# Values projected behind each half's scores, copied ahead of the exponentials, and heads 4 and 5 scaled by one operation

## The chip, the cores and the metric

One Trainium2 chip, all 8 of its cores; each core runs the same program on its own image. The metric is the device time of one execution in microseconds, on the slowest core.

## The reference, cut to what matters

A batch of 8 images of 16 x 16 positions and 96 channels goes through four blocks: a spectral filter with an MLP, a convolution with scans and an MLP, causal attention with a binarized feed-forward part, and causal attention with a mixture of four experts. The change is in the two attentions alone (`L2_attn` and `L3_attn`; they differ in the weights and in a bias behind the projection):

```python
t = _to_tokens(x)                                  # 256 tokens x 96 channels for each image
t = t + _L2_attn_ref(_ln_t(t), ...)
...
t = t + _L3_attn_ref(_ln_t(t), ...)
...
qkv = x @ w_attn                                   # 96 x 288
q, k, v = jnp.split(qkv, 3, axis=-1)               # 6 heads of 16
att = jnp.einsum('bqhd,bkhd->bhqk', q, k) * scale
att = jnp.where(causal[None, None], att, jnp.finfo(att.dtype).min)
att = jax.nn.softmax(att, axis=-1)
out = jnp.einsum('bhqk,bkhd->bqhd', att, v).reshape(b, t, c)
return out @ w_proj
```

## The kernel before, in words

Each core holds one image: 256 tokens as two halves of 128 on the partitions (`X`, 128 x 2 x 96). All weights come in by DMA in the first third of the program; from then on everything stays on the chip. The order of the work on each engine is written out by hand, with one semaphore for each kind of result, and an instruction that waits holds up all that stands behind it on its engine. PSUM has 8 banks of 512 fp32 columns, which the stages reuse by a written plan.

One attention (`attention(a, l)` on TensorE from L557, `attention_act` on ScalarE from L888, `attention_dve` on VectorE from L1181; a = 0 and 1) goes like this. The norm's mean is taken into the weights and its factor `rstd` is applied later, so the tokens are turned raw.

- TensorE turns the two halves of `X` (L566) and spreads `rstd` over a row (L574); ScalarE and VectorE copy them to `raw_t` and `r_wide`. For each half TensorE projects the queries and keys of heads 0 to 3 (L581), in strips of 32 rows for each head, and VectorE scales them into `qk_t` (L1188, 128 x 256, `qk_ready`).
- TensorE makes the scores of heads 0 to 3 in two parts (L603): part 0 is the first 128 queries against the first 128 keys, behind the first `qk_ready`; part 1 is the other queries against all 256 keys, behind the second. Four heads in four 32-row strips are issued together, each matmul in two passes. The causal mask was put into the score banks before, by a product with the identity (L555). Behind the scores come the values of both halves into bank 3 (L593, `v_filled`), then queries and keys of heads 4 and 5 as one product of 128 output rows by 256 columns (L588, `qkb_filled`), then the masks of heads 4 and 5, and behind `qkb_ready` their scores.
- VectorE takes the maxima, two operations for each head (L1206, `nmax_ready`). Behind head 1 it scales the queries and keys of heads 4 and 5, in two operations of 64 x 256 (L1199), the second of which moves the keys from rows 64 to 127 of the bank to rows 0 to 63. Then come the maxima of heads 2 to 5, and later the copies of the turned probabilities.
- ScalarE takes the exponentials, two operations for each head with a sum (L917, `exp_ready`). Ahead of head 2 it copies the values of the first half into `v_sb` (L907, two operations, scaled by `rstd`), behind head 5 those of the second (`v_ready`), and then the turned probabilities of head 4.
- TensorE turns the probabilities head by head (L627), and behind head 5 multiplies them by the values (L636), turns the reciprocals of the sums (L645), and goes on to the second unit, the output projection (L681) and the next norm.

GpSimd makes `rstd` and widens the reciprocals. SyncE only issues the loads at the start and the two stores at the end.

The lines on ScalarE that set the order there:

```python
                for h in range(NH):
                    if h == VALUES_BEFORE:          # 2
                        copy_values(0)
                    act.wait_ge(nmax_ready, NH * a + h + 1)
                    ...
                copy_values(1)
```

Of the kernel before, what the change touches and what calls it, by code (L numbers as in the profile page):

```python
# [17 lines left out]
ALU = mybir.AluOpType  # L18
# [4 lines left out]
HH, WW, C = 16, 16, 96  # L23
P = 128
TOK = HH * WW
# [94 lines left out]
def build_program(nc):  # L120
# [6 lines left out]
    with ctx:  # L127
# [146 lines left out]

        column = lambda j: image[:, :, j:j + 2 * PAIRS - 1:2]

        HALF_BANKS, QK_BANK, V_BANK = (0, 1), 2, 3
        RAW_TURN, CENTRE_BANKS = 2, (7, 6)
        R_SPOTS = ((3, half(0)), (2, half(2)))
        SCORE_BANKS = PROBS_TURN = (4, 5, 6, 7, 0, 1)  # L280
        AV_BANK, REC_BANK, PROJ_BANK = 2, 7, 4
        EARLY_RESIDUAL = (3, 4)
        SCALED_BEHIND, VALUES_BEFORE = 1, 2
        DFT_BANK, SPEC_BANK, SPEC_TURN, IDFT_BANK = 6, 1, 4, 2
        MLP_TURN, MLP_UP, MLP_DOWN = (5, 4), 5, 0
        MIX_BANK, WOUT_BANK, SIGN_BANK, RAW_BANK, SUMS_BANK = 6, 0, 5, 2, 7
# [53 lines left out]
        def _(pe):  # L340
# [211 lines left out]
            def masks(first, last):  # L552

                for h in range(first, last):
                    mm(psum[:, SCORE_BANKS[h], 0:BLOCKS], ident_b[:, :], mask_b[:, :], start=True, stop=False)  # L555

            def attention(a, l):  # L557
# [27 lines left out]
                def queries_keys_b():  # L585

                    pe.wait_ge(r_copied, HALVES * (a + 1))
                    ins = mm(psum[:, QK_BANK, 0:TOK], w[:, 2 * n:2 * n + 2 * nb], raw_t[:, :], start=True, stop=True)  # L588
                    ins.then_inc(qkb_filled, 1)

                def new_values():
                    for t in range(HALVES):
                        ins = mm(psum[:, V_BANK, C * t:C * t + C], raw_t[:, half(t)], w[:, QKV_W - C:QKV_W],  # L593
                                 start=True, stop=True)
                    ins.then_inc(v_filled, 1)

                def scores(u, part_of):

# [55 lines left out]
                for t in range(HALVES):  # L654
                    pe.wait_ge(qk_ready, HALVES * a + t + 1)
                    scores(0, t)
                new_values()
                queries_keys_b()
                masks(UNITS[0][1], NH)
                pe.wait_ge(qkb_ready, 2 * (a + 1))  # L660
                for t in range(HALVES):
                    scores(1, t)

# [2 lines left out]
                for h in range(NH):  # L666
                    turn_probs(h)
                    if h in EARLY_RESIDUAL:
# [1 line left out]
                        pe.wait_ge(probs_dve, len(PROBS_DVE) * a + t + 1)  # L670
                        pe.wait_ge(x_updated, HALVES * ((UP_F2 if a else UP_L1) - 1) + t + 1)
                        mm(psum[:, PROJ_BANK + t, 0:C], ident, X[:, t, :], start=True, stop=False)
                pe.wait_ge(v_ready, HALVES * (a + 1))
                probs_copied(UNITS[0][1])
                values(0)
                turn_recs()
# [117 lines left out]
        def _(act):  # L794
# [93 lines left out]
            def attention_act(a, l):  # L888
                load_table(ACT.Exp)
                act.wait_ge(turn_filled, turn_no(l, 0))  # L890
                nc.scalar.activation(raw_t[:, half(0)], psum[0:C, RAW_TURN, half(0)], ACT.Copy).then_inc(turned_act, 1)
                for t, (bank, cols) in enumerate(R_SPOTS):
                    act.wait_ge(r_filled, HALVES * a + t + 1)
                    nc.scalar.activation(r_wide[:, half(t)], psum[:, bank, cols], ACT.Copy, scale=HD ** -0.25
                                         ).then_inc(r_copied, 1)

                def copy_probs(h):

                    act.wait_ge(probs_turned, NH * a + h + 1)
                    nc.scalar.activation(probs_t[:, h, :], psum[:, PROBS_TURN[h], 0:BLOCKS], ACT.Copy).then_inc(probs_act, 1)  # L900

                def copy_values(t):

                    act.wait_ge(v_filled, a + 1)
                    act.wait_ge(v_zero, 1)
                    for u, (h0, n) in enumerate(UNITS):
                        ins = nc.scalar.activation(v_sb[:, t, h0:h0 + n, HD * u:HD * u + HD], fresh[:, t, h0:h0 + n, :],  # L907
                                                   ACT.Copy, scale=rstd[:, l, t:t + 1])
                    ins.then_inc(v_ready, 1)

                fresh = psum[:, V_BANK, 0:HALVES * C].rearrange("p (t h d) -> p t h d", t=HALVES, h=NH)
                for h in range(NH):
                    if h == VALUES_BEFORE:
                        copy_values(0)
                    act.wait_ge(nmax_ready, NH * a + h + 1)
                    for t, cols in enumerate(QUERY_COLS):
                        ins = nc.scalar.activation(probs[:, h, cols], psum[:, SCORE_BANKS[h], cols], ACT.Exp,  # L917
                                                   bias=nmax[:, t, h:h + 1], accum_out=prob_sums[:, t, h:h + 1])
                    ins.then_inc(exp_ready, 1)
                copy_values(1)  # L920
                for h in PROBS_ACT:
                    copy_probs(h)
                act.wait_ge(rec_filled, a + 1)
                nc.scalar.activation(rec_t[:, :], psum[:, REC_BANK, 0:TOK], ACT.Copy).then_inc(rec_turned, 1)
                load_table(ACT.Gelu)
# [38 lines left out]
        def _(dve):  # L964
# [216 lines left out]
            def attention_dve(a, l):  # L1181
# [11 lines left out]
                def scale_b():  # L1193

                    n = UNITS[1][1] * STRIP
                    dve.wait_ge(qkb_filled, a + 1)
                    for j in range(2):
                        rows = slice(n * j, n * j + n)
                        nc.vector.tensor_tensor(qk_t[0:n, 1, j, :], psum[rows, QK_BANK, 0:TOK], r_wide[rows, :], ALU.mult  # L1199
                                                ).then_inc(qkb_ready, 1)  # L1200

                def maxima(h):

# [350 lines left out]
```

## Time and profile before

| | us |
|---|---|
| runs of the kernel before | 97.17, 97.56, 100.71 (median 97.56) |
| the profiled execution's own time | 96.95 |
| its span on the slowest core, core 1 | 95.2 |
| spans of all cores | 94.5 to 95.2 |
| busy: TensorE, its weight loads, VectorE, ScalarE, GpSimd | 82.9, 58.7, 61.0, 43.9, 25.5 |

The span is the time from the first to the last instruction of a core; 1.75 us of the execution lie around it. In the rows, PE is TensorE, PEld its weight loads, DVE VectorE, ACT ScalarE, POOL GpSimd. The end of a matmul is modelled; the next instruction often starts before the end of the one ahead of it, so distances are taken from start to start, or from an end to the start of what waited for it.

### The profile page before, as it was taken

The numbers are of one execution on the slowest core, as the hardware profiler recorded it, in microseconds if no ns is written. First come the engines' busy times: TensorE is split into PE (matmuls) and PEld (weight loads), VectorE is DVE, ScalarE is ACT, GpSimd is POOL, SyncE is SP. The second block draws the span as 40 slices with busy tenths as digits, with TensorE's granted clock in tenths as the row PEclk, the third lists the DMA queues.
The fourth block names the chain that finished last, engine by engine and source line by source line (L and its number), as shares of the span: only waits on it lengthen the run. The fifth ranks groups of instructions, "written<-read, shape, count | busy, mean of one in ns | idle before, by whom it ended". The sixth has DMA issues, their size and how long they took to land.

```text
span 95.2 us, 1739 instructions; the slowest of 8 cores (94.5 to 95.2 us)
## 1 busy us (share of the span) xinstructions
PE 82.9 (87%) x604; PEld 58.7 (62%) x604; DVE 61.0 (64%) x210; ACT 43.9 (46%) x135; POOL 25.5 (27%) x56
## 2 busy tenths in 40 slices
PE   5939989999999998999789889799697896899990
PEld 2335546769379883876466458363564644899990
DVE  3349594685784568544898376838469946495751
ACT  4327431115521032582599560346429958396410
POOL 7145499450730044040002040000600113043000
PEclk9999999999999999999999999999999999999999
DMA  1979999996000000000000000000000000000001
GB/s 37 127 233 263 261 354 390 390 298 261 19 3 0 0 0 0 7 0 0 0 3 0 7 0 0 0 0 0 3 3 7 0 0 0 0 0 0 0 7 41
DMA packets 2052, 6.46 MB, mean 68 GB/s; under 512 B 490, under 2 KB 755, under 8 KB 1915
## 3 DMA queue, kind: packets, MB, share of 16 engines
q1 hardware_dynamic: 2025, 6.34, 22.1%
q8 instruction: 5, 0.08, 0.4%
q14 instruction: 4, 0.03, 0.1%
q10 hardware_dynamic: 18, 0.01, 0.0%
HBM read 6.25 MB, written 0.10 MB: 67 GB/s over the span
## 4 chain that ended last, share of the span: by engine, by line
PE 54%; ACT 16%; DVE 12%; DMA 9%; issue 3%; SPq 2%; POOL 2%; DVEq 0%; POOLq 0%; ACTq 0%
ACT probs L917 10%; DMA pack_w_sb<-pack_w 9%; PE psum L784 6%; PE psum L517 4%; PE psum L775 4%; PE psum L396 3%; PE psum L404 3%; ACT L812 3%; PE psum L636 2%; PE psum L346 2%; PE psum L603 2%; PE psum L435 2%; DVE normed L983 2%; PE psum L532 2%; PE psum L494 2%
## 5 line engine op out<-in xcount | busy, mean ns | idle before, releaser
L1371 POOL TENSOR_TENSOR rstd<-moments,exponent 128x1 f32<-128x1 f32 x18 | 9.9, 559 | 35.0 <-DVE moments L1177 14.4
L346 PE MATMUL psum<-warm 128*64 128x512 bf16 x37 | 11.7, 430 | 1.0 <-POOL warm L1382 1.0
L917 ACT ACTIVATE probs<-psum,nmax 128x128 f32<-128x128 f32 (+1 forms) x24 | 9.8, 429 | 4.2 <-DVE nmax L1206 4.2
L346 PEld LDWEIGHTS psum<-warm 128*64 128x64 bf16 x37 | 3.8, 121 | 6.5 <-issue 3.7
L1206 DVE TENSOR_REDUCE nmax<-psum 128x1 f32<-128x128 f32 (+1 forms) x24 | 6.7, 350 | 1.6 <-PE psum L603 1.6
L812 ACT ACT_TABLE_LOAD x5 | 6.4, 1283 | 1.5 <-PEq L1549 1.4
L627 PE MATMUL psum<-ident,probs 128*128 128x128 f32 x36 | 5.9, 288 | 0.8 <-ACT probs L917 0.5
L784 PEld LDWEIGHTS psum<-pack_l_sb,hidden 128*128 128x128 f32 x48 | 5.8, 192 | 0.2
L1406 POOL TENSOR_TENSOR by_im<-pack_w_sb,spectrum_im 96x576 f32<-96x576 f32 (+1 forms) x4 | 5.0, 1256 | 3.2 <-DMA pack_w_sb<-pack_w 1.6
L784 PE MATMUL psum<-pack_l_sb,hidden 128*128 128x96 f32 x48 | 5.8, 273 | 0.0
L1440 POOL COPY rec_wide<-rec 128x64 f32<-128x64 f32 (+1 forms) x6 | 1.4, 254 | 16.3 <-DVE rec L1219 16.3
L603 PE MATMUL psum<-qk_t 32*128 32x128 f32 (+1 forms) x48 | 4.2, 365 | 1.6 <-DVE qk_t L1199 1.3
L627 PEld LDWEIGHTS psum<-ident,probs 128*128 128x128 f32 x36 | 3.8, 140 | 2.8 <-ACT probs L917 1.9
L1213 DVE COPY probs_t<-psum 128x384 f32<-128x384 f32 x10 | 5.1, 542 | 0.6 <-PE psum L627 0.6
L917 ACT ACTIVATION_READ_ACCUMULATOR probs<-psum,nmax 128x1 f32 x24 | 5.1, 214 | 0.0
L1048 DVE TENSOR_TENSOR by_re<-pack_w_sb,psum 104x576 f32<-104x576 f32 (+1 forms) x5 | 4.2, 869 | 1.2 <-DMA pack_w_sb<-pack_w 1.1
L960 ACT ACTIVATE hidden<-psum,pack_l_sb 128x256 f32<-128x256 f32 x9 | 3.9, 471 | 2.2 <-PE psum L775 2.2
L775 PE MATMUL psum<-normed_t,pack_l_sb 96*128 96x256 f32 x18 | 4.5, 387 | 0.0
L517 PE MATMUL psum<-tap_w,pieces 97*128 97x192 f32 x24 | 4.2, 330 | 0.0
L603 PEld LDWEIGHTS psum<-qk_t 32*128 32x128 f32 x48 | 2.3, 183 | 3.0 <-DVE qk_t L1199 2.1
L517 PEld LDWEIGHTS psum<-tap_w,pieces 97*128 97x128 f32 x24 | 3.9, 190 | 0.4 <-issue 0.4
L935 ACT ACTIVATE qh<-qy,qscale 128x128 f32<-128x128 f32 (+1 forms) x4 | 1.7, 457 | 4.1 <-DVE qscale L1248 4.1
(221 smaller groups left out, 183.5 us busy)
## 6 DMA issues: line engine op xcount, KB each, us to landing
pack_l_sb<-pack_l SPq DMA_DIRECT2D x1, 1898.0 KB, 17.5
pack_l_sb<-pack_l SPq DMA_DIRECT2D x1, 837.5 KB, 10.9
pack_w_sb<-pack_w SPq DMA_DIRECT2D x3, 234.0 KB
pack_l_sb<-pack_l SPq DMA_DIRECT2D x1, 674.5 KB, 12.9
pack_w_sb<-pack_w SPq DMA_DIRECT2D x1, 468.0 KB
pack_l_sb<-pack_l SPq DMA_DIRECT2D x1, 385.0 KB, 9.2
pack_m_sb<-pack_m SPq DMA_DIRECT2D x1, 337.5 KB, 9.2
pack_dft_sb<-pack_dft SPq DMA_DIRECT2D x1, 295.0 KB, 4.9
```

The costliest lines, as they stand in the source:

```text
L346: mm(psum[0:WARM, bank, :], warm[:, :], warm[:, :].unsqueeze(1).broadcast_to([P, 512 // WARM, WARM]), start=True, stop=True)
L517: ins = mm(psum[:, PIECE_BANKS[k], 0:INNER], pieces[:, k, dy:dy + HH, :].rearrange("p y x -> p (y x)"), tap_w[:, k, dy, :], start=(dy == 0 ...
L603: ins = mm(psum[:, SCORE_BANKS[h], cols], qk_t[rows, u, 0, half(part_of)], qk_t[rows, u, 1, moving], start=False, stop=(part_of > 0))
L627: ins = nc.tensor.transpose(psum[:, PROBS_TURN[h], half(n)], probs[:, h, half(n)], ident)
L775: mm(psum[:, eup_bank(n), 0:TOK], e_w1[:, e, half(k)], normed_t[:, :], start=True, stop=True).then_inc(eup_filled, 1)
L784: ins = mm(psum[:, edown_bank(e, t), 0:C], hidden[:, e, k, half(t)], e_w2[:, e, k, :], start=(k == 0), stop=(k == HT - 1))
L812: nc.scalar.activation(idle[:, 1:2], idle[:, 0:1], f)
L917: ins = nc.scalar.activation(probs[:, h, cols], psum[:, SCORE_BANKS[h], cols], ACT.Exp, bias=nmax[:, t, h:h + 1], accum_out=prob_sums[:, t ...
L1206: ins = nc.vector.tensor_reduce(nmax[:, t, h:h + 1], psum[:, SCORE_BANKS[h], cols], AX.X, ALU.max, negate=True)
L1213: nc.vector.tensor_copy(probs_t[:, h, :], psum[:, PROBS_TURN[h], 0:BLOCKS]).then_inc(probs_dve, 1)
L1371: nc.gpsimd.tensor_tensor(rstd[:, l, t:t + 1], moments[:, l, t, 1:2], exponent[:, t:t + 1], ALU.pow).then_inc(rstd_ready, 1)
L1406: nc.gpsimd.tensor_tensor(by_im[:, rows, :], weights[0:C], spectrum_im[:, :].unsqueeze(1).broadcast_to(shape), ALU.mult).then_inc(by_im_po ...
```

## The change

On TensorE the values of each half are projected directly behind that half's part of the scores, the first half into bank 3 as before, the second into bank 0 (which held the first half's queries and keys and later takes the scores of head 4). Each half has its own signal. Because of bank 0, TensorE now waits for both value copies ahead of the masks of heads 4 and 5; the wait for them ahead of the products with the values goes. Queries and keys of heads 4 and 5 become two products of 64 output rows by 256 columns, side by side in one bank, so that VectorE scales both in one operation of 64 x 512. On ScalarE both value copies stand ahead of the exponentials.

```diff
--- before.py
+++ after.py
@@ -274,13 +274,13 @@
 
         column = lambda j: image[:, :, j:j + 2 * PAIRS - 1:2]
 
-        HALF_BANKS, QK_BANK, V_BANK = (0, 1), 2, 3
+        HALF_BANKS, QK_BANK, V_BANKS = (0, 1), 2, (3, 0)
         RAW_TURN, CENTRE_BANKS = 2, (7, 6)
         R_SPOTS = ((3, half(0)), (2, half(2)))
         SCORE_BANKS = PROBS_TURN = (4, 5, 6, 7, 0, 1)
         AV_BANK, REC_BANK, PROJ_BANK = 2, 7, 4
         EARLY_RESIDUAL = (3, 4)
-        SCALED_BEHIND, VALUES_BEFORE = 1, 2
+        SCALED_BEHIND = 1
         DFT_BANK, SPEC_BANK, SPEC_TURN, IDFT_BANK = 6, 1, 4, 2
         MLP_TURN, MLP_UP, MLP_DOWN = (5, 4), 5, 0
         MIX_BANK, WOUT_BANK, SIGN_BANK, RAW_BANK, SUMS_BANK = 6, 0, 5, 2, 7
@@ -585,14 +585,15 @@
                 def queries_keys_b():
 
                     pe.wait_ge(r_copied, HALVES * (a + 1))
-                    ins = mm(psum[:, QK_BANK, 0:TOK], w[:, 2 * n:2 * n + 2 * nb], raw_t[:, :], start=True, stop=True)
+                    for j in range(2):
+                        ins = mm(psum[0:nb, QK_BANK, TOK * j:TOK * j + TOK], w[:, 2 * n + nb * j:2 * n + nb * j + nb], raw_t[:, :],
+                                 start=True, stop=True)
                     ins.then_inc(qkb_filled, 1)
 
-                def new_values():
-                    for t in range(HALVES):
-                        ins = mm(psum[:, V_BANK, C * t:C * t + C], raw_t[:, half(t)], w[:, QKV_W - C:QKV_W],
-                                 start=True, stop=True)
-                    ins.then_inc(v_filled, 1)
+                def new_values(t):
+
+                    mm(psum[:, V_BANKS[t], 0:C], raw_t[:, half(t)], w[:, QKV_W - C:QKV_W], start=True, stop=True
+                       ).then_inc(v_filled, 1)
 
                 def scores(u, part_of):
 
@@ -654,10 +655,11 @@
                 for t in range(HALVES):
                     pe.wait_ge(qk_ready, HALVES * a + t + 1)
                     scores(0, t)
-                new_values()
+                    new_values(t)
                 queries_keys_b()
+                pe.wait_ge(v_ready, HALVES * (a + 1))
                 masks(UNITS[0][1], NH)
-                pe.wait_ge(qkb_ready, 2 * (a + 1))
+                pe.wait_ge(qkb_ready, a + 1)
                 for t in range(HALVES):
                     scores(1, t)
 
@@ -670,7 +672,6 @@
                         pe.wait_ge(probs_dve, len(PROBS_DVE) * a + t + 1)
                         pe.wait_ge(x_updated, HALVES * ((UP_F2 if a else UP_L1) - 1) + t + 1)
                         mm(psum[:, PROJ_BANK + t, 0:C], ident, X[:, t, :], start=True, stop=False)
-                pe.wait_ge(v_ready, HALVES * (a + 1))
                 probs_copied(UNITS[0][1])
                 values(0)
                 turn_recs()
@@ -901,23 +902,22 @@
 
                 def copy_values(t):
 
-                    act.wait_ge(v_filled, a + 1)
+                    act.wait_ge(v_filled, HALVES * a + t + 1)
                     act.wait_ge(v_zero, 1)
+                    fresh = psum[:, V_BANKS[t], 0:C].rearrange("p (h d) -> p h d", h=NH)
                     for u, (h0, n) in enumerate(UNITS):
-                        ins = nc.scalar.activation(v_sb[:, t, h0:h0 + n, HD * u:HD * u + HD], fresh[:, t, h0:h0 + n, :],
+                        ins = nc.scalar.activation(v_sb[:, t, h0:h0 + n, HD * u:HD * u + HD], fresh[:, h0:h0 + n, :],
                                                    ACT.Copy, scale=rstd[:, l, t:t + 1])
                     ins.then_inc(v_ready, 1)
 
-                fresh = psum[:, V_BANK, 0:HALVES * C].rearrange("p (t h d) -> p t h d", t=HALVES, h=NH)
+                for t in range(HALVES):
+                    copy_values(t)
                 for h in range(NH):
-                    if h == VALUES_BEFORE:
-                        copy_values(0)
                     act.wait_ge(nmax_ready, NH * a + h + 1)
                     for t, cols in enumerate(QUERY_COLS):
                         ins = nc.scalar.activation(probs[:, h, cols], psum[:, SCORE_BANKS[h], cols], ACT.Exp,
                                                    bias=nmax[:, t, h:h + 1], accum_out=prob_sums[:, t, h:h + 1])
                     ins.then_inc(exp_ready, 1)
-                copy_values(1)
                 for h in PROBS_ACT:
                     copy_probs(h)
                 act.wait_ge(rec_filled, a + 1)
@@ -1194,10 +1194,9 @@
 
                     n = UNITS[1][1] * STRIP
                     dve.wait_ge(qkb_filled, a + 1)
-                    for j in range(2):
-                        rows = slice(n * j, n * j + n)
-                        nc.vector.tensor_tensor(qk_t[0:n, 1, j, :], psum[rows, QK_BANK, 0:TOK], r_wide[rows, :], ALU.mult
-                                                ).then_inc(qkb_ready, 1)
+                    nc.vector.tensor_tensor(qk_t[0:n, 1, :, :], psum[0:n, QK_BANK, :].rearrange("p (j m) -> p j m", j=2),
+                                            r_wide[0:n, :].unsqueeze(1).broadcast_to([n, 2, TOK]), ALU.mult
+                                            ).then_inc(qkb_ready, 1)
 
                 def maxima(h):
```

## Rows read from the trace of the kernel before

**Rows 1.** The page of the profile: its head, and the chain's shares by engine.

```profile
span 95.2 us, 1739 instructions; the slowest of 8 cores (94.5 to 95.2 us)
PE 54%; ACT 16%; DVE 12%; DMA 9%; issue 3%; SPq 2%; POOL 2%; DVEq 0%; POOLq 0%; ACTq 0%
```

**Rows 2.** Chain of waits, first attention: start us, us, what.

```profile
45.60 0.61 DVE nmax L1206 x2
...
47.96 0.39 ACT v_sb L907 x2
48.35 3.25 ACT probs L917 x15
...
51.64 0.55 PE psum L627 x3
```

**Rows 3.** Timeline of ScalarE, first attention: start us, us, engine, line, operation.

```profile
46.24 0.37 ACT L917 ACTIVATE probs<-psum,nmax 128x128 f32<-128x128 f32 x1 [2.11 <-DVE nmax L1206]
...
47.84 0.33 ACT L907 ACTIVATE v_sb<-psum,rstd 128x64 f32<-128x64 f32 x1
...
48.24 0.37 ACT L917 ACTIVATE probs<-psum,nmax 128x128 f32<-128x128 f32 x1
...
51.63 0.34 ACT L907 ACTIVATE v_sb<-psum,rstd 128x32 f32<-128x32 f32 x1
```

**Rows 4.** Timeline of VectorE, first attention, from the scaling on.

```profile
46.67 0.42 DVE L1199 TENSOR_TENSOR qk_t<-psum,r_wide 64x256 f32<-64x256 f32 x1
47.12 0.43 DVE L1199 TENSOR_TENSOR qk_t<-psum,r_wide 64x256 f32<-64x256 f32 x1
47.58 0.29 DVE L1206 TENSOR_REDUCE nmax<-psum 128x1 f32<-128x128 f32 x1
47.79 0.41 DVE L1206 TENSOR_REDUCE nmax<-psum 128x1 f32<-128x256 f32 x1
```

**Rows 5.** Timeline of TensorE, first attention (idle before <- releaser).

```profile
44.40 0.29 PE L603 MATMUL psum<-qk_t 32*128 32x128 f32 x4
44.85 0.50 PE L603 MATMUL psum<-qk_t 32*128 32x256 f32 x4 [0.15 <-DVE qk_t L1188]
45.17 0.39 PE L603 MATMUL psum<-qk_t 32*128 32x256 f32 x4
45.49 0.35 PE L593 MATMUL psum<-pack_l_sb,raw_t 96*128 96x96 f32 x1
45.68 0.39 PE L593 MATMUL psum<-pack_l_sb,raw_t 96*128 96x96 f32 x2
46.01 0.41 PE L588 MATMUL psum<-raw_t,pack_l_sb 96*128 96x256 f32 x1
46.26 0.38 PE L588 MATMUL psum<-raw_t,pack_l_sb 96*128 96x256 f32 x1
46.47 0.49 PE L555 MATMUL psum<-mask_b,ident_b 128*128 128x384 bf16 x2
47.60 0.92 PE L603 MATMUL psum<-qk_t 32*128 32x128 f32 x8 [0.64 <-DVE qk_t L1199]
```

**Rows 6.** Timeline of TensorE, second attention, where the score parts meet.

```profile
69.34 0.29 PE L603 MATMUL psum<-qk_t 32*128 32x128 f32 x4
69.54 0.50 PE L603 MATMUL psum<-qk_t 32*128 32x256 f32 x4
```

**Rows 7.** VectorE's groups by shape: count, busy us, mean ns of one, idle before.

```profile
L1188 DVE TENSOR_TENSOR qk_t<-psum,r_wide 128x256 f32<-128x256 f32 x4 | 1.7, 424 | 1.2 <-ACT r_wide L894 0.6 <-PE psum L581 0.6
L1048 DVE TENSOR_TENSOR by_re<-pack_w_sb,psum 104x576 f32<-104x576 f32 x4 | 2.8, 747 | 0.0
```

**Rows 8.** Timeline of TensorE, first attention, behind the last exponential.

```profile
51.91 0.27 PE L627 MATMUL psum<-ident,probs 128*128 128x128 f32 x1
52.12 0.42 PE L636 MATMUL psum<-probs_t,v_sb 128*32 128x256 f32 x4
```

**Rows 9.** Busy time by stretch: PE, PEld, DVE, ACT, POOL, granted clock, DMA, GB/s.

```profile
45.60:48.30 2.70, 2.06 (x16) 1.35 (x16) 2.64 (x9) 2.06 (x11) 0.00 (x0) 1.00 0.01 3
```

## The prediction

> **What bounds the kernel now.** I read the summary and the chain of waits first. The span is 95.2 us, and TensorE, ScalarE and VectorE all stand on the chain with 12% and more; the 9% of DMA are loads at the start [rows 1], and in the stretch of the first attention its share is 0.01 [rows 9]. So each engine's place must be found in the two attentions, the only stages that the change touches. There the chain runs in one order [rows 2]: the maxima of head 0 (VectorE, from 45.60), then ScalarE almost without a break: exponentials of heads 0 and 1, the first half's value copy (47.96, 0.39), exponentials of heads 2 to 5 (to 51.60). Then TensorE turns head 5's probabilities and multiplies by the values. From there to the end of the stage everything hangs on the last exponential, and every later stage hangs on this one, so what the last exponential gains or loses is what the program gains or loses. The second attention repeats the pattern.
>
> The chain names one engine, and the next view is there to see how close the others are. On ScalarE [rows 3], two heads take 1.60 (46.24 to 47.84), the copy 0.40 (47.84 to 48.24), and ScalarE had idled 2.11 before its first exponential. On VectorE [rows 4], the second maximum of head 2 ends at 47.79 + 0.41 = 48.20. From a maximum's end to an exponential's start 0.04 goes by, so head 2's exponential could not have begun before 48.24 even with no copy ahead of it. It began at 48.24. The reader is to see that two paths end there together: the copy on ScalarE, and on VectorE the scaling of heads 4 and 5 (L1199, two operations, 46.67 to 47.55) that stands between the maxima of heads 1 and 2. Taking the copy away alone would give nothing; the VectorE path has to become shorter too.
>
> **The change part by part.** No DMA is issued or moved, nothing on SP's or POOL's queue changes, and the granted clock is 1.00 in the stretches concerned [rows 9].
>
> *1. The value copies move ahead of the exponentials.* Removed from the middle: 0.40 per attention. Removed behind the exponentials: the other half's copy. That one ended at 51.63 + 0.34 = 51.97 [rows 3], and the product that reads it began at 52.12 [rows 8]; the last transpose ahead of that product started at 51.91 and the product 0.20 later, which part 2 finds to be the plain price of a 128-column pass and a change of shape. So TensorE did not wait for that copy, and its removal gives 0. Added in front: four operations. The first two fall wholly into the 2.11 of idle time. The last two wait for the second half's projection, whose second pass starts at 45.68 + d (d: the delay of part 2) and is over 0.28 later (0.39 for two passes 0.11 apart); with 0.03 for the signal (heads 4, 5: 46.26 + 0.38 = 46.64, VectorE starts at 46.67) they start at 45.99 + d and take 0.40, so the first exponential starts at 46.39 + d, against 46.24. Overhang 0.15 beyond d. By ScalarE alone head 2 could then start at 46.39 + 1.60 = 47.99 + d.
>
> *2. The first half's projection goes between the two parts of the scores.* TensorE now runs one projection (two passes) where it ran straight on. Its price is read from the same engine [rows 5]. From the last score pass (45.17, the last of four 0.02 later) to the first projection pass (45.49) are 0.30; a pass of 256 columns takes 0.21 (46.26 to 46.47), so the change from 32-row tiles to the whole array costs 0.09. The first pass takes 0.19 (45.49 to 45.68), later ones 0.11 each (45.68 to 46.01 for three). Behind a part of 128 columns the projection so starts 0.11 + 0.09 = 0.20 after the last score pass, its second pass 0.19 later, and the next score pass 0.20 after that (0.11 and a change back): 0.59 in all. In the first attention: 44.42 + 0.59 = 45.01 against 44.85 (there TensorE had idled 0.15 for the second queries and keys, which covers a part): d = 0.16. In the second [rows 6]: 69.36 + 0.59 = 69.95 against 69.54, with almost no idle to hide in: d = 0.41. Bounds: with no price for changing shape, 0.11 + 0.19 + 0.11 = 0.41 in place of 0.59, so d is 0 and 0.23; with 0.30 for each change including its pass (the largest such gap in the rows), 0.79, so 0.36 and 0.61. I take the middle: it is the row of this very pair of shapes, though the change back is not shown by itself.
>
> The Trainium skill, "TensorEngine Tiling (Array Packing)", Key Properties, says that going from one tiling mode to another drains TensorE. That speaks against an insertion between two groups of 32-row tiles: two more such changes in each attention. The trace agrees by the 0.09 above. By the rule the sum holds four such drains more than before, without it 0.34 us less than I forecast.
>
> *3. Queries and keys of heads 4 and 5 as two products instead of one.* Each runs over the same 256 columns, so the half-filled output saves nothing: two passes of 0.21 more. Behind the scores stood four projection passes and two of these; now stand two and four. By rows 5 the last pass moves from 46.26 to 45.68 + 0.11 + 0.25 + 0.21 + 0.21 = 46.46 + d, so by 0.20 + d. VectorE was already waiting for just this pass (0.03 behind its end), so its scaling starts at 46.87 + d instead of 46.67.
>
> *4. One scaling of 64 x 512 instead of two of 64 x 256.* Before: 46.67 to 47.58, where the next maximum starts, 0.91. After: 256 elements take 0.424 and 576 take 0.747 [rows 7], 1.01 ns per element more, so 512 take 0.68. The next maximum starts between 0.01 before and 0.03 behind its end; I take its end. Bounds 0.67 and 0.75 (a whole 576-element operation). Head 2's maxima then start at 46.87 + 0.68 = 47.55 + d against 47.58: 0.03 earlier, plus d. The extra products take back what the joined scaling gives.
>
> The Trainium skill, "VectorE: DVE Perf Modes", Two Vector instructions with no wait between them, says that an instruction whose input starts in another group of 32 partitions than the last one read is held until all earlier ones have ended. The trace agrees: the second scaling, on the upper rows, starts 0.03 behind the end of the first (46.67 + 0.42, then 47.12), and the maximum behind it likewise. By it the joined scaling loses that gap, 0.02 us less per attention than I sum.
>
> *5. The new wait.* TensorE waits for both copies before the masks of heads 4 and 5. Behind it stand their scores, then the transposes. The copies end at 45.99 + 0.40 + 0.1 (an operation's record runs on by about that where the next one starts) = 46.5 + d, the last product of part 3 lets go at 46.46 + 0.21 = 46.67 + d, so the wait costs 0. Behind the masks (0.49) the scores wait for the scaling anyway, as before (0.64 idle) [rows 5], now until 47.55 + d; so the copies may end 0.5 us later than this (at 47.06 + d) before the wait costs anything.
>
> **The sum.** Head 2's exponential starts at the later of 47.99 + d (ScalarE) and 48.24 - 0.03 + d = 48.21 + d (VectorE). So the 0.40 taken out of ScalarE's row becomes 0.15 of overhang and 0.22 of waiting, with 0.03 left, and d comes on top: +0.13 in the first attention, +0.38 in the second, 0.5 us together. From the last exponential on, all is shifted alike. The profiled execution, 96.95 us, becomes 97.45. It lies 0.61 under the median of the runs (97.17, 97.56 and 100.71; median 97.56). The two runs that agree have a mean of 97.37; with 0.5 that is 97.9, and this is my time: a loss of half a per cent, inside the 2% that a measurement of this kernel can tell from no change.
>
> **The rivals.**
> - *ScalarE sets the pace after all.* If the scaling isn't held up by the second product (the two products run closer than rows 5 say), head 2 starts at 47.99 + d, 0.25 earlier than before, plus d: -0.09 and +0.16, together +0.1: 97.5. For it: the two paths were level before. Against: VectorE's scaling already waited for that product.
> - *The projection hides as well.* With d at its lower bounds (0 and 0.23) and ScalarE setting the pace: -0.25 and -0.02, together -0.3: 97.1. For it: 0.15 of idle on TensorE in the first attention. Against: no such idle in the second.
> - *Slower: the changes of shape are dear.* Place: TensorE between the two parts of the scores. Price: d of 0.36 and 0.61, and the scaling at 0.75, 0.07 more twice: 0.97 + 0.14 - 0.06, about 1.05 us: 98.4. It decides wherever d is over 0.3. To pass 2% (1.95 us) each insertion would have to cost about 1 us, for which no row speaks.
> - *The change doesn't do what it says*: the copies don't finish in the idle time and the new wait holds heads 4 and 5. It decides only if the copies end over 0.5 us later than worked out, and then first eats the time in which heads 2 and 3 still run (1.60). Nothing in the rows makes a copy that late; one us beyond all that in each attention would give 99.9.
>
> **How the numbers follow.** Forecast 0.60; ScalarE's pace 0.18; projection hidden too 0.10; dear changes 0.10; held heads 0.02. The sum's own bounds, -0.3 to +1.05, on 97.37 give 97.1 to 98.4; repeated runs differ by 0.4, so I widen to 96.8 to 98.7. Faster by over 2% needs a gain of twice the whole copy in each attention: 0.02. Slower by over 2%: 0.03. Within: 0.95.
>
> **What would show it.** Right: the second part of the scores starts later behind the first by some 0.15 and 0.4; the first maximum moves by as much; the joined scaling takes 0.68 and starts 0.2 later behind the first maximum than the first scaling did; ScalarE idles about 0.2 just before head 2's exponentials, released by VectorE; TensorE shows no idle time before the masks of heads 4 and 5 put down to ScalarE. Wrong: ScalarE runs from head 0 to head 5 without a gap (the first two rivals), the score parts lie over 0.3 further apart in the first attention (dear changes), or a wait of TensorE for the copies.

## The result and the profile after

| | before | after |
|---|---|---|
| median of the runs, us | 97.44 | 98.12 |
| ratio, 95% interval | | 1.0085 [1.006, 1.011] |
| the profiled execution, us | 96.95 | 98.29 |
| its span on the slowest core, us | 95.2 (core 1) | 96.6 (core 3) |

By the ratio the change costs 0.8 us, between 0.6 and 1.1: less than 2%, and clearly above zero. (Two of the seven runs of the kernel before, 98.83 and 100.71, were in a slower state of the chip; the ratio leaves them out, the medians do not, and those lie 0.7 apart.) In a later comparison the same changed kernel stood at 1.005 [1.003, 1.007] (below). The forecast was a loss of 0.5 us and 97.9.

The slowest core's chain of waits through the first attention (start us, us, what):

```profile
45.01 0.43 PE psum L604 x8
45.45 0.39 PE psum L595 x2
45.84 0.64 PE psum L604 x8
46.48 0.39 PE psum L595 x2
46.87 1.02 PE psum L589 x4
...
47.92 0.68 DVE qk_t L1197
48.60 0.54 DVE nmax L1205 x2
...
49.16 3.36 ACT probs L918 x16
...
52.56 0.55 PE psum L628 x3
```

Against [rows 2] the reader is to see what has left the chain and what has come in. The maxima of head 0, the exponentials of heads 0 and 1 and the first half's value copy (two operations) are gone from it; in their place stand the first half's projection (45.45) between the two score parts, the second half's, the two products of heads 4 and 5 and the joined scaling. Only from head 2 on (49.16) does ScalarE set the pace. So head 2's exponential is where the paths meet, and VectorE's path is the later one.

How TensorE's part of it comes about is in its timeline, the first attention (to 48.66) and then the two score parts of the second (from 70.27):

```profile
45.16 0.29 PE L604 MATMUL psum<-qk_t 32*128 32x128 f32 x4
45.38 0.35 PE L595 MATMUL psum<-pack_l_sb,raw_t 96*128 96x96 f32 x1
45.56 0.28 PE L595 MATMUL psum<-pack_l_sb,raw_t 96*128 96x96 f32 x1
45.77 0.50 PE L604 MATMUL psum<-qk_t 32*128 32x256 f32 x4
46.09 0.39 PE L604 MATMUL psum<-qk_t 32*128 32x256 f32 x4
46.41 0.35 PE L595 MATMUL psum<-pack_l_sb,raw_t 96*128 96x96 f32 x1
46.60 0.28 PE L595 MATMUL psum<-pack_l_sb,raw_t 96*128 96x96 f32 x1
46.80 0.43 PE L589 MATMUL psum<-raw_t,pack_l_sb 96*64 96x256 f32 x1
47.07 0.38 PE L589 MATMUL psum<-raw_t,pack_l_sb 96*64 96x256 f32 x1
...
47.50 0.38 PE L589 MATMUL psum<-raw_t,pack_l_sb 96*64 96x256 f32 x1
47.81 0.34 PE L555 MATMUL psum<-mask_b,ident_b 128*128 128x384 bf16 x1
...
48.66 0.37 PE L604 MATMUL psum<-qk_t 32*128 32x128 f32 x1 [0.34 <-DVE qk_t L1197]
...
70.27 0.29 PE L604 MATMUL psum<-qk_t 32*128 32x128 f32 x4
...
70.88 0.50 PE L604 MATMUL psum<-qk_t 32*128 32x256 f32 x4
```

From the second passes of part 0 to part 1 are 0.61 in both attentions, where it was 0.45 and 0.20 [rows 5, 6]: d, the delay that the forecast's part 2 is about, is 0.16 and 0.41 (0.17 and 0.41 as medians over the cores). Then a step that the forecast did not have: behind the projection (46.60) the products with 64 output rows start 0.20 later (46.80), not 0.11, and the masks stand 0.31 behind the last of them (47.50 to 47.81), not 0.22.

VectorE, first attention:

```profile
46.50 0.29 DVE L1205 TENSOR_REDUCE nmax<-psum 128x1 f32<-128x128 f32 x1 [0.95 <-PE psum L604]
...
47.92 0.68 DVE L1197 TENSOR_TENSOR qk_t<-psum,r_wide 64x512 f32<-64x512 f32 x1 [0.27 <-PE psum L589]
48.53 0.27 DVE L1205 TENSOR_REDUCE nmax<-psum 128x1 f32<-128x128 f32 x1
48.73 0.41 DVE L1205 TENSOR_REDUCE nmax<-psum 128x1 f32<-128x256 f32 x1
```

The joined scaling takes 0.68, but it starts 1.42 behind the first maximum (1.10 before), held by the products for 0.27. The next maximum starts 0.07 before the scaling's end, where it started 0.03 behind the end of the second scaling before [rows 4]. ScalarE, first attention:

```profile
45.88 0.32 ACT L909 ACTIVATE v_sb<-psum,rstd 128x64 f32<-128x64 f32 x1 [0.99 <-PE psum L595]
...
46.91 0.32 ACT L909 ACTIVATE v_sb<-psum,rstd 128x64 f32<-128x64 f32 x1 [0.54 <-PE psum L595]
...
47.30 0.37 ACT L918 ACTIVATE probs<-psum,nmax 128x128 f32<-128x128 f32 x1
...
48.79 0.23 ACT L918 ACTIVATION_READ_ACCUMULATOR probs<-psum,nmax 128x1 f32 x1
49.16 0.37 ACT L918 ACTIVATE probs<-psum,nmax 128x128 f32<-128x128 f32 x1
```

Four copies fill the former idle time, the first exponential comes right behind them, and ahead of head 2 ScalarE stands still: its next instruction could have started 0.09 behind the start of the last one at 48.79, as elsewhere in its row, and starts 0.37 behind it. That is 0.28 of new waiting, for the maximum that ends at 48.73 + 0.41 = 49.14.

What lies behind the attentions did not change: from the product with the values to the next attention's first scaling 16.52 before and 16.53 after, from the second such product to the end of the span 18.44 and 18.43. The stretch ahead of the first attention, in which nothing was changed, differs from core to core and from execution to execution. Its end, the first scaling, comes at 43.25 before and 43.57 after (medians over the cores), and in the ten other profiled executions of this study, whose kernels share that stretch, between 43.16 and 43.56. So the two spans must not be compared as they stand: of the 1.4 us between the slowest cores (95.2 and 96.6), some 0.75 lie ahead of the first scaling (43.60 on core 1 before, 44.36 on core 3 after), and only 0.6 in the attentions.

All kernels of this study in one table, for the first and the second attention: us from the start of VectorE's scaling of the first half's queries and keys (L1188 before), medians over the eight cores of the profiled execution.

| kernel | score part 1 | scaling of heads 4, 5 | head 2's exponential | last exponential's end | product with values |
|---|---|---|---|---|---|
| before | 1.24, 0.89 | 3.07, 2.72 | 4.63, 4.29 | 7.96, 7.61 | 8.49, 8.14 |
| after | 1.41, 1.30 | 3.56, 3.46 | 4.81, 4.70 | 8.14, 8.03 | 8.67, 8.56 |
| after, again | 1.41, 1.30 | 3.57, 3.45 | 4.81, 4.70 | 8.14, 8.03 | 8.67, 8.56 |
| e1 | 1.24, 0.90 | 3.39, 3.05 | 4.64, 4.29 | 7.97, 7.62 | 8.50, 8.15 |
| e2 | 1.41, 1.30 | 3.21, 3.10 | 4.76, 4.66 | 8.09, 7.98 | 8.62, 8.51 |
| e3 | 1.24, 0.89 | 3.62, 3.27 | 4.87, 4.51 | 8.19, 7.84 | 8.72, 8.37 |
| e4 | 1.24, 0.89 | 3.57, 3.22 | 4.35, 4.00 | 7.71, 7.36 | 8.48, 8.13 |
| e5 | 1.41, 1.30 | 3.74, 3.63 | 4.52, 4.41 | 7.88, 7.77 | 8.64, 8.54 |
| e6 | 1.64, 1.53 | 3.79, 3.68 | 5.03, 4.92 | 8.36, 8.26 | 8.89, 8.78 |
| e7 | 1.24, 0.89 | 3.07, 2.72 | 4.63, 4.28 | 7.96, 7.61 | 8.78, 8.43 |
| e8 | 1.41, 1.30 | 3.45, 3.34 | 4.70, 4.59 | 8.02, 7.92 | 8.55, 8.45 |
| e9 | 1.25, 0.90 | 3.57, 3.22 | 4.35, 4.00 | 7.71, 7.36 | 8.24, 7.89 |

The last column is what the rest of the program hangs on. (The experiments e1 to e9 are described below.) After against before it is 0.18 + 0.42 = 0.60 us.

### The profile page after: what moved, and what is told of

Its sections match the earlier page's. It is cut to its first block, busy times and chain, and to the rows that moved or that the text cites. A ratio compares the mean times of both kernels' runs of the same rounds, so it can differ in the third digit from the quotient of the medians.

```text
span 96.6 us, 1745 instructions; the slowest of 8 cores (95.4 to 96.6 us)
## 1 busy us (share of the span) xinstructions
PE 86.5 (90%) x608; PEld 60.6 (63%) x608; DVE 60.6 (63%) x208; ACT 44.5 (46%) x135; POOL 25.4 (26%) x56
## 4 chain that ended last, share of the span: by engine, by line
PE 64%; ACT 13%; DVE 11%; DMA 5%; issue 2%; POOL 2%; SPq 0%; POOLq 0%; DVEq 0%; ACTq 0%
ACT probs L918 7%; PE psum L785 5%; DMA pack_dft_sb<-pack_dft 5%; PE psum L517 4%; PE psum L776 4%; PE psum L346 4%; PE psum L396 3%; PE psum L404 3%; ACT L813 3%; PE psum L415 2%; PE psum L604 2%; PE psum L637 2%; PE psum L435 2%; PE psum L589 2%; PE psum L442 2%
## 5 line engine op out<-in xcount | busy, mean ns | idle before, releaser
L346 PE MATMUL psum<-warm 128*64 128x512 bf16 x37 | 12.9, 467 | 1.0 <-POOL warm L1381 1.0
```

Of the source, the lines that this page charges most:

```text
L346: mm(psum[0:WARM, bank, :], warm[:, :], warm[:, :].unsqueeze(1).broadcast_to([P, 512 // WARM, WARM]), start=True, stop=True)
```

## Experiments

**e1: the insertion taken away.** The changed kernel with the first half's projection ahead of part 0:

```diff
+                pe.wait_ge(r_copied, HALVES * a + 1)
+                new_values(0)
                 for t in range(HALVES):
                     pe.wait_ge(qk_ready, HALVES * a + t + 1)
                     scores(0, t)
-                    new_values(t)
+                new_values(1)
```

> The changed kernel, with the first half's value projection moved from between the two score parts to ahead of part 0 (behind a wait for the first copied rstd spread). Theory (the insertion delays part 1 by 0.17 and 0.41 us, and everything behind part 1 with it): TensorE has 0.15 us of idle ahead of part 1 in the first attention and about 0.24 ahead of part 0 in the second, so the delay goes, part 1 starts 0.66 and 0.41 us behind part 0 as in the kernel before, the last exponential of each attention ends 0.17 and 0.41 earlier than in the changed kernel, together 0.58, and the time is that of the kernel before within 0.2 us. Rival (the loss comes from the copies standing ahead of the exponentials, or from the new wait): the last exponentials stay 0.17 and 0.41 late and the time stays 0.8% above before.

Measured: ratio 0.9994 [0.997, 1.002], the time of the kernel before. Part 1 and the last exponential are back where they were in both attentions, within 0.01. Only the distance expected for the first attention missed: there part 0 itself starts 0.20 later, so part 1 stands 0.46 behind it and not 0.66, and the idle time ahead of part 1 takes that up. The chain of waits of the first attention:

```profile
43.84 0.45 PE psum L581 x4
44.29 0.20 PE psum L595 x2
44.48 1.10 PE psum L604 x16
```

The projection there stands directly behind products of its own shape (L581) and takes 0.20 for both passes; the change to the scores' shape behind it was there before as well, and the two score parts run on without a break. So the whole loss is the insertion's delay of part 1; the copies ahead of the exponentials, the two products, the joined scaling and the new wait together cost and gain nothing.

**e6: the insertion doubled.** In the changed kernel, the first half's projection twice between the score parts:

```diff
+                    if t == 0:
+                        mm(psum[:, V_BANKS[t], 0:C], raw_t[:, half(t)], w[:, QKV_W - C:QKV_W], start=True, stop=True)
                     new_values(t)
```

> The changed kernel with the first half's value projection issued twice between the score parts (the second writes the same result over the first). It parts the insertion's price into work and changes of tile shape. Theory (0.19 of the second attention's 0.41 are the two changes of shape, paid once for the whole insertion): the second copy adds two plain passes, 0.22 us, so part 1 starts 1.05 us behind part 0 in both attentions (0.83 in the changed kernel). Rival (the price is work alone, 0.41 for each projection): 1.24.

Measured: part 1 starts 1.05 behind part 0 in both attentions (0.83 after). The chain of waits, first attention, the added copy at 45.57:

```profile
45.13 0.43 PE psum L604 x8
45.57 0.39 PE psum L659 x2
45.96 0.22 PE psum L595 x2
46.18 0.64 PE psum L604 x8
```

A second projection adds 0.22, a first one about 0.4. The difference, 0.19, is paid once, for going from 32-row tiles to the whole array and back: the 0.09 of [rows 5] twice. That was one row's figure for one direction; here both directions are in it. That the shape is the reason, and not merely other operands, agrees with e1, where the same projection behind products of its own shape shows no such price. One profiled execution took 98.82; the rows carry this one.

**e8: the products at full width.** The changed kernel, both products of heads 4 and 5 with 128 output rows; the upper 64 are read by nothing:

```diff
-  mm(psum[0:nb, QK_BANK, TOK * j:TOK * j + TOK], w[:, 2 * n + nb * j:2 * n + nb * j + nb], raw_t[:, :],
+  mm(psum[:, QK_BANK, TOK * j:TOK * j + TOK], w[:, 2 * n + nb * j:2 * n + nb * j + 2 * nb], raw_t[:, :],
```

> The changed kernel with the two products of heads 4 and 5 at 128 output rows each instead of 64 (the upper 64 rows of each are not read by anything). The same number of passes over the same columns. Theory (in the changed kernel the first of the four passes starts 0.205 us behind the projection and the masks 0.31 behind the last, because 64 output rows are another tile shape than 128): with full width the first pass starts 0.11 behind the projection and the masks 0.22 behind the last pass, the joined scaling starts about 1.31 us behind the first maximum instead of 1.42, and head 2's exponential and the last one come 0.1 us earlier in each attention. Rival (four passes cost what they cost): no shift.

Measured: the scaling and all behind it 0.11 earlier in each attention (table), at twice the output. The chain of waits, first attention:

```profile
46.17 0.91 PE psum L589 x4
...
47.10 0.68 DVE qk_t L1197
```

Four passes take 0.91 in place of 1.02. So going from 128 output rows to 64 and back cost what a change of shape costs, and this is the 0.1 that the forecast's part 3 missed: at full width the scaling starts 1.30 behind the first maximum, the 0.20 over 1.10 that was forecast. One profiled execution took 97.4, too few for a verdict on the time; the rows carry this one.

**e2: the joined scaling undone in the changed kernel.**

```diff
-                    for j in range(2):
-                        ins = mm(psum[0:nb, QK_BANK, TOK * j:TOK * j + TOK], w[:, 2 * n + nb * j:2 * n + nb * j + nb], raw_t[:, :],
-                                 start=True, stop=True)
+                    ins = mm(psum[:, QK_BANK, 0:TOK], w[:, 2 * n:2 * n + 2 * nb], raw_t[:, :], start=True, stop=True)
...
-                    nc.vector.tensor_tensor(qk_t[0:n, 1, :, :], ...
+                    for j in range(2):
+                        rows = slice(n * j, n * j + n)
+                        nc.vector.tensor_tensor(qk_t[0:n, 1, j, :], psum[rows, QK_BANK, 0:TOK], r_wide[rows, :], ALU.mult
...
```

> The changed kernel with queries and keys of heads 4 and 5 as one product again and two scalings of 64 x 256. Theory (two products cost what the joined scaling gives back): the scaling starts about 0.3 us earlier behind the first maximum (1.09 as in the kernel before, 1.42 in the changed one) and takes 0.91 instead of 0.61 until the next maximum, so head 2's exponential starts within 0.05 us of where it does in the changed kernel, and the time is the changed kernel's within 0.2 us, 0.6 above before. Rival (the joined scaling is a gain of its own): head 2's exponential starts 0.2 to 0.3 later in each attention and the time is 0.4 to 0.6 us above the changed kernel's.

Measured: ratio 1.006 [1.003, 1.009], head 2's exponential 0.05 earlier than in the changed kernel in both attentions. The chain of waits, first attention:

```profile
45.58 1.13 DVE nmax L1204 x4
46.72 0.32 DVE qk_t L1197
...
47.07 0.42 DVE qk_t L1197
...
47.52 0.63 DVE nmax L1204 x2
```

VectorE goes from the maxima into the scaling without waiting and needs two operations for it; the joined one starts later and is shorter. The two ways differ by 0.05, and the change's way is the slower one.

**e3: the joined scaling alone in the kernel before**, with its values left as they were (the reverse of e2's diff, applied to the kernel before).

> The kernel before with the joined scaling alone: two products of 64 rows and one scaling of 64 x 512, the values as before. Theory: the last pass of the two products now stands behind four projection passes and comes about 0.55 us later than the one product's last pass did, the scaling starts that much later and takes 0.61 instead of 0.91 until the next maximum, so head 2's maxima come 0.25 us later, its exponential too, and the time grows by 0.5 us for both attentions. Rival (the joined scaling shortens VectorE's path): head 2's exponential keeps its place behind the value copy and the time stays within 0.1 us of before.

Measured: head 2's exponential and the product with the values 0.23 later in both attentions, together 0.46; ratio 1.003 [1.000, 1.006], so 0 to 0.5 us. The rows agree with the theory; the interval alone would hardly tell it from nothing.

**e7: one copy fewer between the exponentials.** The kernel before with the first half's copy moved behind head 5:

```diff
                 for h in range(NH):
-                    if h == VALUES_BEFORE:
-                        copy_values(0)
...
-                copy_values(1)
+                for t in range(HALVES):
+                    copy_values(t)
```

> The kernel before with the first half's value copy moved from ahead of head 2 to behind head 5, beside the other one, so that nothing but exponentials stands between head 0 and head 5. Theory (VectorE's path to head 2 ends at the same time as the copy did): head 2's exponential starts where it did, 4.05 and 3.81 us behind part 0, with a new idle of about 0.4 on ScalarE ahead of it, the last exponential ends at the same time, and the four copies behind it make the product with the values 0.2 to 0.3 later in each attention: 0.4 to 0.6 us slower. Rival (the copy on ScalarE was what delayed head 2): head 2 starts 0.4 earlier and the time falls or stays.

Measured: ratio 1.004 [1.002, 1.007]. Head 2's exponential starts at 4.63 and 4.28, as before, though nothing stands ahead of it now:

```profile
48.31 0.37 ACT L915 ACTIVATE probs<-psum,nmax 128x128 f32<-128x128 f32 x1 [0.28 <-DVE nmax L1205]
```

This is ScalarE's timeline in the first attention; the bracket names VectorE's maximum (0.28 idle from the end of the last record on, 0.4 from where the next instruction could have started). So the copy was free where it stood: it filled a wait. The product with the values comes 0.29 later in each attention, since all four operations of the two copies now stand behind the last exponential. The chain of waits goes through them to the product:

```profile
51.64 0.78 ACT v_sb L907 x4
...
52.46 0.86 PE psum L636 x16
```

**e5 and e4: the scaling off the path.** e5 is the changed kernel with one number changed, e4 is e1 with the same:

```diff
-        SCALED_BEHIND = 1
+        SCALED_BEHIND = 2
```

> The changed kernel with one difference: the joined scaling stands behind head 2's maxima. Theory: the 0.28 us that ScalarE waits ahead of head 2 in the changed kernel goes, the last exponentials end 0.26 us earlier in each attention than in the changed kernel, and what is left against the kernel before is the insertion's 0.17 + 0.41 less twice 0.26, about +0.06 us: no measurable difference. Rival (head 2 waits for something else than the scaling): still 0.6 us above before.

> The changed kernel with the first half's projection ahead of part 0 (as in e1_first_ahead) and the joined scaling behind head 2's maxima instead of head 1's. Theory (two paths end at head 2's exponential: VectorE's through the scaling, and ScalarE's, which is 0.27 us shorter since the copies have left its middle): with the scaling out of VectorE's way ScalarE runs from head 0 to head 5 without a gap, the last exponential of each attention ends 0.25 to 0.27 us earlier than in the kernel before, together 0.5, ratio about 0.995. Rival (the scores of heads 4 and 5, now later by one head, become late): a new wait of ScalarE ahead of head 3 or 4, and no gain.

Measured: e5 1.006 [1.004, 1.009], as slow as the changed kernel, where no measurable difference from the kernel before was expected; e4 0.998 [0.996, 1.000], where 0.995 was. Half of the theory stands: with the scaling behind head 2 that head's exponential starts 0.28 to 0.29 earlier and the last one ends 0.25 to 0.26 earlier (e5 against after, e4 against before). But the product with the values moves by 0.01 to 0.03 only. The other half fell, and the rival named for e4, late scores, is true in part: not at ScalarE, which shows no new wait, but at VectorE. The chain of e4, first attention, and behind it the line of VectorE's timeline for head 4's first maximum:

```profile
47.77 0.60 DVE qk_t L1199
...
48.41 0.97 PE psum L604 x8
49.39 1.13 DVE nmax L1207 x4
50.52 0.93 DVE probs_t L1214 x2
51.45 0.11 DVE rec L1220
51.56 0.89 DVE probs_t L1214 x2
...
52.59 0.86 PE psum L637 x16
```

```profile
49.37 0.29 DVE L1207 TENSOR_REDUCE nmax<-psum 128x1 f32<-128x128 f32 x1 [0.48 <-PE psum L604]
```

No ScalarE is left in the chain. The scaling now comes a head later, so the scores of heads 4 and 5 do as well, and VectorE idles 0.48 for them. Behind the last maximum it copies the turned probabilities of heads 0 to 3 one after the other, and the product waits for the fourth. Counted as in the table, in the first attention, the fourth copy ended at 8.24 in the kernel before, 0.25 ahead of the product; in e4 it ends at 8.33, and the product starts 0.14 behind it. So before, the product could have come only about 0.1 earlier until it met this third path, and the late scores, which move the fourth copy by 0.09, took even that.

**e9: that path shortened too.** e4, with head 3's copy on ScalarE, which is free behind the last exponential, and head 4's on VectorE:

```diff
-PROBS_ACT = (4,)
+PROBS_ACT = (3,)
```

> e4_first_ahead_behind2 with head 3's turned probabilities copied by ScalarE behind the last exponential, and head 4's by VectorE in its place (the other way round before). In e4 the last exponential ended 0.25 us earlier than in the kernel before, but the product with the values started only 0.03 earlier: VectorE's four copies of heads 0 to 3 had become the last to arrive. Theory: with three copies ahead of that product VectorE is done 0.4 us earlier, the product starts 0.2 to 0.25 us earlier in each attention than in the kernel before, and the ratio is about 0.995. Rival (ScalarE's copy, which can only start behind the last exponential, comes as late as VectorE's did): the product starts where it did in e4, ratio 0.998.

Measured: ratio 0.995 [0.993, 0.997], 0.5 us less than the kernel before; the product with the values starts 0.25 earlier in each attention. In the chain of waits the product (52.43) now follows the last transposes (52.04) again, not the fourth copy, though the scores of heads 4 and 5 are as late as in e4:

```profile
52.04 0.39 PE psum L628 x3
52.43 0.79 PE psum L637 x16
```

**The changed kernel again.**

> The changed kernel again, beside the kernel before on the same chip. The two attentions of the trace are together 0.58 us longer than before, the time of the first comparison rose by 0.85% (0.8 us). Theory (the attentions are all of it, the rest is what loads and runs differ by): a ratio around 1.006, from the start of part 0 to the end of the last exponential 7.55 us in both attentions. Rival (something outside the attentions grew too): a ratio of 1.0085 again, and a stretch outside them longer on all cores.

Measured: 1.005 [1.003, 1.007], and the same rows to 0.01. The 0.60 us of the attentions, 0.6%, lie in this interval and at the lower edge of the first one. Nothing behind the attentions was seen to grow, and the stretch ahead of them varies by as much without a change. Why the first comparison came out above the second is open; it is about 0.3 us.

## Why the forecast held, and which terms were off

The main step held: the loss is the first half's projection between the two score parts, forecast at 0.16 and 0.41, measured at 0.17 and 0.41, and shown by e1 (gone without it) and e6 (work and changes of shape apart). The rule of the Trainium skill, "TensorEngine Tiling (Array Packing)", Key Properties, that another tiling mode drains TensorE, is borne out by 0.19 us for the two changes together.

That the copy ahead of head 2 was free, because VectorE's maximum ended with it, held as well (e7), and so did the overhang: the first exponential starts 0.31 and 0.55 later, which is d + 0.14; 0.15 was forecast. The copy behind head 5 was not on the path: the product with the values still starts 0.53 behind the last exponential. The new wait cost nothing: TensorE was still busy with the products when the copies ended (47.12 + 0.28 = 47.40, masks at 47.81), and behind the masks it idled 0.34 for the scaling. The list of waits puts 0.4 us of idle time of the weight loads ahead of the masks down to the copies, as they were the last signal to come. But in e8, with the same wait, the masks stand 0.22 behind the last product pass, as they did in the kernel without it.

Two terms were mis-sized, in opposite directions. In part 3 the products were taken at four plain passes, 0.20 later than before; they came 0.32 later (both beyond d), since 64 output rows cost a change of shape (e8). In part 4 the next maximum was set at the joined scaling's end; it starts 0.07 before. The rows had shown as much: the second maximum of head 2 starts at 47.79, 0.08 before the first one's end at 47.58 + 0.29 = 47.87 [rows 4]. The Trainium skill, "VectorE: DVE Perf Modes", Two Vector instructions with no wait between them, agrees: a maximum whose input starts in the same partitions as the scaling's is not held, and the joined scaling, unlike the second of the two before, starts at row 0. The forecast quoted that rule and then left it out of its sum. Net, head 2's maxima started 0.02 us later beyond d where 0.03 earlier was forecast, and its exponential 0.01 later beyond d: 0.6 in place of 0.5 over both attentions. That the two terms partly cancelled was luck: alone, the first would have added about 0.25 us over both attentions, and the second would have taken off 0.15.

One statement was true of this change and not beyond it: that all behind the last exponential shifts with it. That holds when the exponential comes later. When it came 0.25 earlier and the scores of heads 4 and 5 later (e4, e5), VectorE's copies took over. Whether they would have cut the gains of the first two rivals as well, in which VectorE's path becomes shorter too, no run shows. Of the other two rivals, dear changes of shape were ruled out by 0.19 for two of them, and the wait for the copies held up nothing.

## What to carry to other kernels

- Before moving work out of a chain, look at what else arrives where it ends, and at what the move makes late. Here ScalarE's copy and VectorE's scaling ended together at head 2's exponential, and VectorE's copies had only about 0.1 us of room at the product. Taking out the first brought head 2's exponential no nearer (e7), taking out two left the product where it was within 0.03 (e4), and only with the third did it come 0.25 earlier (e9).
- Small products between groups of differently tiled ones are paid for by the change of shape: the same projection cost 0.41 between the score parts and nothing ahead of them, where it stood beside its own shape and in an idle gap.
- A merged operation has to be counted with what must be ready for it. One scaling for two saved 0.30 and asked for products that came 0.32 later.

## What the runs showed of the hardware that was not expected

- A product of 64 output rows behind one of 128 costs about as much as a change between row tiles and the whole array: four passes take 1.02 in place of 0.91, and the next product of 128 rows stands 0.31 behind the last pass in place of 0.22 (e8).
- VectorE's next operation can start before the end of the one ahead, by 0.07 us behind the 64 x 512 scaling, where it had started 0.03 behind the end of a scaling that read rows 64 to 127.
